# Decoder layer: a GpSimd wait behind each inverse root, and 52 matmuls of constants in the feed-forward part

### Which function is being tuned?

```python
def _layernorm(x):  return (x - mean(x)) / sqrt(var(x) + 1e-5)

x = _layernorm(x + self_attention(x))             # ALiBi bias, softmax over 112 keys
x = _layernorm(x + cross_attention(x, ctx))       # softmax over the 112 queries, 375 context rows
x = _layernorm(x + feed_forward(x))

def feed_forward(x):                              # act_qdq: 16 bits, one scale for the whole tensor
    x    = act_qdq(x)
    up   = act_qdq(x @ w_up.T);  gate = act_qdq(x @ w_gate.T)
    gate = act_qdq(gate * qdq_u16(sigmoid(gate)))
    return act_qdq(gate * up) @ w_down.T
```

### What does the change do?

GpSimd, having issued the inverse root of an item, waits until VectorE has written the normalised item of the same norm (`x1_done` or `x2_done`) before it goes on with its list. TensorE gets 52 more matmuls, whose results nobody reads: 10 behind the spread of the first maximum, 22 ahead of the spread of the last one, and 20 at the start of the down projection.

```diff
@@ attention, GpSimd: inverse_root(n, k)
                 pool.wait_ge(var_done[k], n.times(1, 1))
                 pool.tensor_tensor(rstd[k][:], vare[k][:], half[0:L, :], ALU.pow).then_inc(rstd_done[k], 1)
+                pool.wait_ge((x1_done, x2_done)[k], n.times(1, 1))
@@ gate_and_up, TensorE
+            def keep_busy(count):
+
+                for _ in range(count):
+                    pe.matmul(spare[0][:, 0:P], ident[:], ident[:], start=True, stop=True)
+
             pe.wait_ge(ones_done, 1)
             top["x"].tensor(pe)
+            keep_busy(10)
             over_groups(pe, gate_step)
             turn_down(0)
             turn_down(1)
             over_groups(pe, up_step)
             over_groups(pe, hidden_step)
+            keep_busy(22)
             top["h"].tensor(pe)
@@ down, TensorE
+            for _ in range(20):
+                pe.matmul(obank[TG - 1][0:L, 0:D], wd[0][:, 0, 0:L], wd[0][:, 0, :], start=True, stop=True)
             for t in range(TG):
                 tile(0, t)
```

### Where does the old version spend its time?

How to read it: one execution, slowest core, us unless ns; L and a number is a source line. 1 busy time by engine, 2 the same in 40 slices (tenths; PEclk the granted TensorE clock), 3 DMA queues, 4 the chain that set the end, 5 groups by cost and what they waited for, 6 DMA issues and landing times. The chain is left out here.

```text
span 1159.7 us, 28563 instructions
## 1 busy us (share of the span) xinstructions
PE 1002.5 (86%) x7826; PEld 853.9 (74%) x7826; DVE 948.6 (82%) x1983; ACT 900.1 (78%) x3030; POOL 532.3 (46%) x588
## 2 busy tenths in 40 slices
PE   1468999999989999899998999999759999897698
PEld 1357777777777777787777778777529988786698
DVE  6346889888898889998889888899754579899598
ACT  1367999899988989889998898898544589654795
POOL 0122455454554545545455454565420047677243
PEclk9879999999999999999999999999979999999799
DMA  5136666666666666666656666665500000000133
GB/s 171 47 115 172 183 177 180 175 181 186 166 177 173 190 167 172 175 176 180 184 166 178 173 187 167 172 178 146 159 13 1 1 1 0 1 1 0 53 103 99
DMA packets 138146, 149.15 MB, mean 129 GB/s; under 512 B 17283, under 2 KB 137827, under 8 KB 138089
## 3 DMA queue, kind: packets, MB, share of 16 engines
q1 hardware_dynamic: 136128, 148.04, 45.7%
q10 hardware_dynamic: 1960, 0.42, 0.3%
HBM read 94.47 MB, written 53.94 MB: 128 GB/s over the span
## 5 line engine op out<-in xcount | busy, mean ns | idle before, releaser
L576 POOL TENSOR_TENSOR Ph<-Px 125x448 f32<-125x448 f32 x128 | 147.2, 1150 | 170.7 <-ACT Px L686 170.7
L667 ACT ACTIVATE Ps<-score,nmax_s 112x112 f32<-112x112 f32 x512 | 174.8, 399 | 10.6 <-DVE nmax_s L861 10.6
L678 ACT ACTIVATE Px<-score,nmax_h 125x112 f32<-125x112 f32 x512 | 172.5, 370 | 0.4 <-DVE nmax_h L854 0.3
L593 POOL TENSOR_TENSOR Vn<-Vx,rZc 125x128 f32<-125x128 f32 x192 | 75.9, 402 | 182.5 <-DVE rZc L842 182.5
L854 DVE TENSOR_REDUCE nmax_c<-score 125x8 fp32r<-125x896 f32 x128 | 138.8, 1085 | 21.0 <-PE score L1138 20.0
L686 ACT ACTIVATE Px<-score 125x896 f32<-125x896 f32 x128 | 117.5, 918 | 17.5 <-PE score L1149 9.4
L1138 PE MATMUL score<-QxS,KxS 96*125 96x224 f32 x768 | 127.7, 290 | 3.9 <-DMA QxS<-Qx_parts 2.0
L667 ACT ACTIVATION_READ_ACCUMULATOR Ps<-score,nmax_s 112x1 f32 x512 | 129.5, 253 | 0.0
L583 POOL TENSOR_TENSOR Ps<-Ps,rZs 112x896 f32<-112x896 f32 x64 | 107.7, 1682 | 42.5 <-DVE rZs L899 42.4
L1196 PE MATMUL work<-ident,Ps 112*112 112x112 f32 x512 | 75.6, 273 | 57.2 <-DVE Kx L883 52.6
L1138 PEld LDWEIGHTS score<-QxS,KxS 96*125 96x125 f32 x768 | 103.3, 191 | 22.3 <-issue 11.0
(11 more groups left out here) (225 smaller groups left out, 3111.6 us busy)
## 6 DMA issues: line engine op xcount, KB each, us to landing
KxS<-Kx_parts SPq DMA_DIRECT2D x192, 187.5 KB, 3.4
Kx_parts<-Kx SPq DMA_DIRECT2D x64, 375.0 KB, 4.0
ctx_in<-in_ctx SPq DMA_DIRECT2D x32, 375.0 KB
KsS<-Ks_parts SPq DMA_DIRECT2D x192, 56.0 KB, 2.2
QsS<-Qs_parts SPq DMA_DIRECT2D x96, 112.0 KB, 3.0
QxS<-Qx_parts SPq DMA_DIRECT2D x192, 56.0 KB, 3.3
Ks_parts<-Ks SPq DMA_DIRECT2D x32, 224.0 KB, 1.9
Qs_parts<-Qs SPq DMA_DIRECT2D x32, 224.0 KB, 3.1
```

The costliest lines, as they stand in the source:

```text
L576: pool.tensor_tensor(Ph[p][:], Px[u % NPX][:, :, 0:L // 2], Px[u % NPX][:, :, L // 2:L], ALU.add)\
L593: pool.tensor_tensor(Vn[u % NPX][:], Vx[n.par][:, c, P * t:P * (t + 1)].rearrange("s (h e) -> s h e", h=OCT), rZc[u % NPX][:].rearrange("s ...
L667: ins = act.activation(Ps[:, g, :], score[slot][0:L, h // QUAD, (h % QUAD) * L:(h % QUAD + 1) * L], ACT.Exp, bias=nmax_s[:, g:g + 1], accu ...
L678: ins = act.activation(Px[u % NPX][:, h, :], score[SLOT_OF[f"C{u}"]][0:C, h // QUAD, (h % QUAD) * L:(h % QUAD + 1) * L], ACT.Exp, bias=max ...
```

### How fast was the old version?

| what | value |
|---|---|
| time, median of 3 runs | 1163.14 us (1162.52 to 1168.79) |
| profiled execution: time, span | 1161.52 us, 1159.7 us |
| busy share of the span: TensorE, VectorE, ScalarE, GpSimd | 86%, 82%, 78%, 46% |
| mean granted TensorE clock | 0.962 |
| transposes of probabilities (L1196, TensorE): idle time before them | 57.2 us, of which 52.6 ended with VectorE's Kx (L883) |
| first matmul of the gate stage, of the down projection: start | 870.01 us, 1083.89 us |
| TensorE's first 24 matmuls of the down projection | 1083.89 to 1089.15 us, 0.41 to 0.42 us each for most; 0.28 us later |
| granted clock in 1080 to 1120 us and 1120 to 1160 us | 0.89, 0.97 |

### Faster or slower?

The edit saved 5.1% of the run time.

| | before | after |
|---|---|---|
| time, median | 1162.83 us (4 runs) | 1103.32 us (4 runs, 1101.99 to 1104.98) |
| ratio after / before, 95% interval | | 0.9487 (0.944 to 0.9535) |
| profiled execution: time, span | 1161.52 us, 1159.7 us | 1103.74 us, 1101.9 us |
| one step of the attention part | 23.95 us | 22.06 us |
| last `norm_cross` to the end of the span | 298.0 us | 295.0 us |

The kernel became faster by 59.5 us, 8.5 us more than the 51 us forecast and inside the range. A step is worked out from the first and last start of `norm_self`, 31 steps apart: (823.4 - 81.1) / 31 before, (765.8 - 82.0) / 31 after.

The account below looks back on a forecast made before the run. The prediction took TensorE (92.7% busy) and ScalarE (89.4%) to pace the attention part. 1.5 us for 32 items, 48 us, plus 3 us of feed-forward: 1163 - 48 - 3 = 1112 us, range 1099 to 1132, chance of faster 0.94.

Parts of the forecast that it names:

- the 51 us forecast: Whole kernel: 48 us off the attention part and 3 us off the feed-forward part, from 1163 to 1112 us.
- read as waiting for GpSimd: Attention step: 1.85 us of norm_self's 2315 ns is waiting for GpSimd; freed, it takes 0.47 us.
- at most 1.7 us of a step could go: Attention part: a step is 23.9 us, TensorE's busy 92.7% is 22.2 us of it.
- ScalarE as a brake: Attention part: ScalarE, 89.4% busy, may give only half of the gain.
- as forecast in sum: Feed-forward part: 3 us counted for gate stage and down projection together.
- the 2 forecast: Gate stage: starts at a clock of 0.66 over 6 us; running warm saves at most 2 us.
- The down projection, forecast at about 2 us: Down projection: starts slow for 5 us, worth about 2 us more by the table.
- GpSimd's delay: Attention step: GpSimd's two operations slide 1.2 us later, hidden; if not hidden, 38 us slower, about 1201 us.
- the wait behind the cross-attention root: Attention step: norm_cross already runs alone, so no gain and no cost there.

### Why was the prediction right on the cause and short on the size?

**The main cause.** The kernel became faster because VectorE's normalisation behind self-attention is no longer held by GpSimd: its median fell from 2315 to 474 ns. VectorE's Kx behind it, which empties the PSUM bank that TensorE's next transposes fill, came earlier, and TensorE's wait for Kx fell from 48.0 to 0.5 us over 29 steps of the attention part. With the wait behind the self-attention root alone the kernel took 1108.09 us where the kernel before took 1166.27 us (ratio 0.9524; full change 0.9487). With no wait, but the two GpSimd operations cut to one head of eight, it took 1107.96 us. With the wait moved between the two operations, so that one of them still overlaps, the normalisation took 1229 ns, TensorE's wait was 20.0 us and the time 1130.03 us. Time follows the hold.

**What the overlap does.** The normalisation was read as waiting for GpSimd to leave the memory that both use. In the steps looked at it ended 0.28 us behind the second of two GpSimd operations that followed each other, or 0.27 us behind the only one left, though it takes 0.47 us alone: it is held to the end of the operation, not slowed in part. The Trainium skill (SBUF — State Buffer, "Who interferes with whom" and "Summary: rules for kernel authors") says that a VectorE instruction with two inputs in SBUF contends with a GpSimd instruction that reads SBUF, and that the one issued second fully blocks until the first finishes. The traces agree on the hold: the normalisation, with its two inputs in SBUF, took 2.31 us for 0.47 us of work. They do not agree on the order in each case: in the step at 415.96 us of the kernel before, the second GpSimd operation started 0.90 us behind the normalisation and still went first.

**What was mis-sized.** The prediction said that at most 1.7 us of a step could go, because TensorE was busy for 22.2 us of it; it then took 1.5 us for 32 items, 48 us, to leave room for ScalarE as a brake. These are TensorE's windows from the first to the last of the 32 normalisations, 31 steps, before and after (A:B, us, busy of PE/PEld/DVE/ACT/POOL, granted clock, DMA share, GB/s):

```profile
81.09:823.37 742.28, 684.81 (x5992) 572.24 (x5996) 648.55 (x1472) 656.77 (x2676) 376.12 (x481) 0.98 0.63 176
```

```profile
82.00:765.79 683.79, 674.78 (x5992) 562.01 (x5996) 592.50 (x1472) 647.51 (x2676) 378.26 (x481) 1.00 0.69 191
```

They lost 58.5 us for the same matmuls. TensorE's idle time fell by 48.5 us (57.5 to 9.0). That is the term that was forecast at 48, and the match is in part luck: most steps lost 1.7 to 1.8 us and not 1.5, as ScalarE, up from 89% to 97% busy, did not bind; the steps in which the pipeline fills and empties, and four in which the normalisation took only 1.30 us, lost less. TensorE's busy time fell by 10.0 us, and this the prediction put at nothing. It comes from six of the 31 steps, whose granted clock was 0.85 or 0.93 before and 1.00 after. Two steps that follow each other, before and after; the first ran at full clock in both kernels, the second is one of the six:

```profile
391.77:415.96 24.19, 22.35 (x200) 18.59 (x199) 21.72 (x50) 21.85 (x90) 12.48 (x17) 1.00 0.62 176
415.96:441.41 25.45, 23.65 (x200) 19.96 (x199) 21.64 (x51) 21.92 (x90) 12.45 (x17) 0.93 0.60 167
```

```profile
368.86:391.33 22.47, 22.45 (x200) 18.58 (x199) 19.70 (x51) 21.66 (x90) 12.54 (x16) 1.00 0.68 189
391.33:413.38 22.05, 22.05 (x200) 18.45 (x199) 19.53 (x50) 21.37 (x90) 12.53 (x16) 1.00 0.70 194
```

At full clock the busy time of a step stayed, 22.35 us before and 22.45 us after; the 22.2 us of the prediction came from a window that also held the step at 0.93. Such steps came with the long wait, but not with each one: behind the first step there were five in the kernel before, seven with the added matmuls alone, where the wait stays, and none in the four executions in which the wait is gone or cut to 0.7 us (the full change, the self-attention wait alone, the wait moved between the operations, the operations cut to one head). Why one step falls to the low clock and the next does not stays open.

**What was not foreseen: the pipeline's end.** From the last normalisation behind self-attention to the last behind cross-attention the profiled executions took 38.3 us before and 41.1 us after, with the same number of matmuls (198) at a clock of 0.89 and 0.77. It differs from one execution to the next, and goes with the clock: 38.6 us at 0.89 with the self-attention wait alone, 40.4 us at 0.77 with the added matmuls alone. Why the clock differs was not tested. It gave 2.8 us back; and the start up to the first normalisation took 0.9 us longer. In spans: 58.5 - 2.8 - 0.9 + 3.0 (feed-forward) = 57.8 us = 1159.7 - 1101.9.

**The added matmuls.** The feed-forward part, from the last normalisation to the end, got 3.0 us shorter, as forecast in sum, but not where forecast. It took 298.0 to 299.0 us in the four executions without the added matmuls, and 293.8 and 295.0 us in the two with them. The gate stage's first 18 matmuls took 4.13 us instead of 5.83 us, since the ten matmuls ahead of it (4.47 us, joined to it without a gap) had brought the clock up: the first 6 us of the stage ran at 0.96 and 0.98 with them, at 0.66 to 0.68 in the four executions without. That is 1.7 us of the 2 forecast. The down projection, forecast at about 2 us, gained 0.4 us in the profiled execution (75.8 to 75.4 us): its matmuls still ran at 0.41 us for 4.2 us behind the twenty added ones. With the added matmuls alone that same stretch ran at 0.28 us from its second matmul on, and the down projection took 73.5 us. The other 0.9 us of the 3.0 fell between these two places and was not traced to a cause. The 22 matmuls ahead of the last maximum changed nothing that the traces show: the two matmuls that spread it take 0.80 us before and after. All 52 alone gave a ratio of 0.9963 (0.9929 to 0.9997).

**What was right about the cost.** GpSimd's delay was forecast to stay hidden, and the wait behind the cross-attention root to bring nothing. From 100 to 740 us GpSimd waits 39.1 us for the one normalisation and 78.8 us for the other, and VectorE's sums wait 23.6 us for GpSimd; none of it reaches TensorE. The second half of the probabilities was said to be transposed about 3.5 us after the normalisation's start in the step read; there it was 6.46 us (422.42 - 415.96). After the change it is 3.62 us (417.00 - 413.38), still 1.29 us behind the end of GpSimd's multiplication.

### What carries over to other kernels?

Where one instruction takes several times as long as its twin of the same shape, look for an operation of the engine that shares its memory access in the same microseconds before looking at the instruction itself. An engine with slack can be made to wait for a short operation that stands on the critical path; a wait that costs GpSimd 1.3 us a step was worth 1.9 us to the kernel. A limit worked out from an engine's busy time is no floor where part of that time was run at a low clock: here that was 10.0 us of 58.5.

### What did the runs show of the hardware that was not expected?

- Two GpSimd operations that follow each other mostly hold the VectorE instruction through both: in 24 of the 32 steps of the kernel before it took 2.31 to 2.33 us. It started at 415.96, the first operation ended at 416.90, and it ended at 418.27. In four steps it came in between; then it took 1.30 us, and the second operation 1.38 or 1.39 us instead of 1.13. The starts of the three lie alike to 0.01 us in both cases, so what decides is not shown. One of the four:

```profile
175.39 1.68 POOL L583 TENSOR_TENSOR Ps<-Ps,rZs 112x896 f32<-112x896 f32 x1
...
176.12 1.30 DVE L942 SCALAR_TENSOR_TENSOR x<-r,mv,rstd 112x256 f32<-112x256 f32 x1
...
177.03 1.39 POOL L576 TENSOR_TENSOR Ph<-Px 125x448 f32<-125x448 f32 x1
```

- The profile counts the held time as VectorE's busy time, with no idle and no releaser: 2.31 us for 0.47 us of work. VectorE's 88.5% busy of before held about 1.84 us of it in most steps, 7.7 points of a step of 23.95 us.
- TensorE's clock came up at different moments behind like work. Twenty matmuls of 4.58 us and then 0.61 us of idleness led in one execution to 4.2 us more at 1.2 GHz (granted clock 0.50 from 1026.48 to 1030.68 us) and in another to 2.4 GHz from the second matmul on:

```profile
1021.30 4.58 PE L1877 MATMUL obank<-w_gateT_hi 128*112 128x256 f32 x20 [1.75 <-PEq L1391]
...
1026.48 0.56 PE L1871 MATMUL obank<-w_gateT_hi,w_upT_hi 128*112 128x256 f32 x1 [0.61 <-ACT w_upT_lo L1792]
1026.84 0.41 PE L1872 MATMUL obank<-w_gateT_lo,w_upT_hi 128*112 128x256 f32 x1
...
1030.83 0.28 PE L1873 MATMUL obank<-w_gateT_hi,w_upT_lo 128*112 128x256 f32 x1
```

This fence is the down projection's start after the full change; the other execution is that of the added matmuls alone, shown with its experiment.
